# Four row-tiled products for the rows of biases, a later addition on GpSimd, and a new order of all engines in a decoder layer

**Profile.** The page is one execution under the profiler, slowest core; times in us unless marked ns, Lnnn a source line. Parts: engine busy times, 40 slices in busy tenths (PEclk is TensorE's granted clock), DMA queues, the critical chain, the costliest instruction groups (busy, mean ns, idle before and its releaser), DMA issues.

```text
span 223.6 us, 4129 instructions; the slowest of 8 cores (222.6 to 223.6 us)
## 1 busy us (share of the span) xinstructions
PE 211.4 (95%) x1611; PEld 173.1 (77%) x1611; DVE 126.1 (56%) x322; ACT 97.7 (44%) x228; POOL 38.6 (17%) x72
## 2 busy tenths in 40 slices
PE   6999999999999999799899899999999999999991
PEld 6776888988975777456457798697899999999980
DVE  1049551945778877997992574774442625252223
ACT  0745185037587897967898121492201010000000
POOL 8953020421002120212003412000200000000001
PEclk9999999999999999999999999999999999999999
DMA  4999840002599912500001704462700264361001
GB/s 117 228 323 284 213 110 3 1 0 56 136 219 280 302 68 76 205 4 0 3 1 19 265 3 133 148 213 106 248 1 3 57 224 144 141 207 75 3 0 41
DMA packets 9887, 26.05 MB, mean 117 GB/s; under 512 B 1870, under 2 KB 5906, under 8 KB 8332
## 3 DMA queue, kind: packets, MB, share of 16 engines
q1 hardware_dynamic: 9706, 25.40, 38.0%
q10 hardware_dynamic: 162, 0.39, 0.6%
HBM read 23.25 MB, written 0.23 MB: 105 GB/s over the span
## 4 chain that ended last, share of the span: by engine, by line
PE 70%; issue 11%; DVE 9%; ACT 7%; POOL 1%; POOLq 0%
PE psum L1185 34%; PE psum L1568 8%; PE psum L1436 5%; PE psum L1405 4%; PE psum L1358 3%; PE psum L1449 3%; ACT QS L738 3%; PE psum L1210 2%; DVE MX L973 2%; PE psum L1507 2%; PE psum L1194 2%; DVE sel L832 1%; PE psum L1486 1%; DVE SM L1075 1%; PE psum L1419 1%
## 5 line engine op out<-in xcount | busy, mean ns | idle before, releaser
L973 DVE TENSOR_REDUCE MX<-psum 112x1 f32<-112x375 f32 x64 | 33.2, 543 | 9.7 <-PE psum L1405 9.4
L760 ACT ACTIVATE TH<-psum 128x448 f32<-128x448 f32 x16 | 8.7, 543 | 55.6 <-PE psum L1185 55.6
L1157 DVE SCALAR_TENSOR_TENSOR HG<-TH,psum 128x448 f32<-128x448 f32 x16 | 9.9, 620 | 35.0 <-ACT TH L760 35.0
L1185 PE MATMUL psum<-H2T,FF_RAW 128*128 128x112 f32 (+1 forms) x192 | 28.0, 302 | 0.0
L1185 PEld LDWEIGHTS psum<-H2T,FF_RAW 128*128 128x128 f32 x192 | 26.9, 191 | 0.6 <-ACT H2T L803 0.3
L749 ACT ACTIVATE STAGE<-psum 125x448 f32<-125x448 f32 x48 | 23.7, 540 | 4.1 <-PE psum L1436 3.4
L1405 PE MATMUL psum<-KS,QS 128*112 128x376 f32 x64 | 22.9, 399 | 0.8 <-DVE MX L973 0.5
L1436 PE MATMUL psum<-QS,KS 128*125 128x448 f32 x48 | 17.6, 417 | 1.4 <-ACT QS L738 0.9
L1185 PE MATMUL psum<-H2T,LATE_RAW 128*128 128x112 f32 x128 | 15.5, 275 | 0.0
L1405 PEld LDWEIGHTS psum<-KS,QS 128*112 128x112 f32 x64 | 10.7, 176 | 6.0 <-DVE MX L973 3.4
L1185 PEld LDWEIGHTS psum<-H2T,LATE_RAW 128*128 128x128 f32 x128 | 15.2, 192 | 0.2
(11 more groups left out here) (214 smaller groups left out, 390.3 us busy)
## 6 DMA issues: line engine op xcount, KB each, us to landing
FF_RAW<-in_w13P SPq DMA_DIRECT2D x6, 1024.0 KB, 6.8
IN_RAW<-in_w13P SPq DMA_DIRECT2D x3, 1024.0 KB, 6.7
KS<-KHL SPq DMA_DIRECT2D x24, 94.0 KB, 2.7
LATE_RAW<-in_w13P SPq DMA_DIRECT2D x2, 1024.0 KB, 6.4
PD_RAW<-in_e_w2P SPq DMA_DIRECT2D x3, 512.0 KB, 7.9
KV_RAW<-in_e_w2P SPq DMA_DIRECT2D x3, 512.0 KB, 7.5
CTX_RAW<-in_e_w2P SPq DMA_DIRECT2D x3, 512.0 KB, 7.6
FF_RAW<-in_w1T SPq DMA_DIRECT2D x1, 1024.0 KB, 8.9
```

Of the source, the lines that this page charges most:

```text
L760: act.activation(TH[q % 2][:], PM[:, 2 * (q % 2), 0:EC * S], ACT.Tanh, scale=0.5).then_inc(tanh_sb, 1)
L973: dve.tensor_reduce(MX[:, G * g + j:G * g + j + 1], MB[u][c][h % 2][0:S, 0:SK], AX, ALU.max, negate=True).then_inc(mx, 1)
L1157: dve.scalar_tensor_tensor(HG[q % 2][:], TH[q % 2][:], 1.0, gate, ALU.add, ALU.mult).then_inc(hg_sb, 1)
L1185: ins = pe.matmul(o, l, r, start=(t == 0), stop=(t == len(parts) - 1))
```

**Timings so far.**

| | before |
|---|---|
| time, median of 3 runs | 226.7 us (225.33 to 226.83) |
| the profiled execution's own time | 225.35 us |
| its span on the slowest core | 223.6 us (all cores 222.6 to 223.6) |
| granted TensorE clock, by core | 0.995 to 1.0 |
| TensorE matmul busy | 211.4 us (95%) |
| VectorE busy | 126.1 us (56%) |
| ScalarE busy | 97.7 us (44%) |
| GpSimd busy | 38.6 us (17%) |
| records of the filler `idle0.1` | 6, from 43.3 to 43.9 us, median 275 ns |

**Reference program.**

```python
x = layernorm(x + linear_attention_block(x))        # 16 heads, elu features, residual, FFN of 1024 with gelu
x = layernorm(x + differential_cross_attention(x, ctx))
x = layernorm(x + causal_attention_and_experts(x))  # rope, 16 query and 4 key heads, 8 experts, top 2

# the rows of biases and weights that this case is about:
x = residual + attn @ w_out.T + b_out;  x = layernorm(x, gamma, beta)
x = x + gelu(x @ w1.T + b1) @ w2.T + b2
attn = a1 - (exp(sum(lq1 * lk1)) - exp(sum(lq2 * lk2)) + LAMBDA_INIT) * a2
attn = attn * rsqrt(mean(attn * attn) + EPS) * subln_w * (1 - LAMBDA_INIT)
x_cross = attn @ Wp.T + bp
h = x * rsqrt(mean(x * x) + EPS) * ln1_w            # and ln2_w ahead of the experts
```

**Patch.**

1. The 4 rows of biases are loaded to partitions 0, 32, 64 and 96 in place of 0 to 3. Each of the four products takes 32 partitions (the last one 16) in place of 112, and all four are issued in one piece, `rows0`. One signal tells that they are done.
2. GpSimd's addition `acc0` (the experts' accumulator) waits for the normalisation `h2n` in place of its input.
3. VectorE's wait for the six steps of lambda stands ahead of the first use, no longer behind the steps.
4. The fillers `idle0.1` (3 products) and `idle1.0` (2 transposes) are gone; `idle3.0` (4 transposes) is new, ahead of `A.scores0.2`.
5. The lists of all four engines are new. Of each the beginning is shown.

```diff
 TENSOR_ORDER = """
-A.xT A.k rows0 A.q A.v A.kf0 rows1 A.ctxT0 A.ctxT1 A.qf0 A.kv0 A.kv1 A.xk0 A.xk1 B.xT A.at0 A.at1 B.k B.q A.atT B.v A.wo B.kf0
-A.xv0 B.qf0 A.x1T A.xv1 A.h0 A.h1 A.h2 A.h3 A.w2_0 A.w2_1 A.w2_2 A.w2_3 B.kv0 B.kv1 A.xv2 B.at0 B.at1 idle0.1 B.ctxT0 A.x2T B.ctxT1 B.atT
+A.xT A.k A.q rows0 A.v A.kf0 A.qf0 B.xT A.ctxT0 A.ctxT1 B.k A.kv0 A.kv1 B.q B.v A.at0 A.at1 B.kf0 A.atT B.qf0 A.wo A.xk0 A.xk1
+B.kv0 A.x1T B.kv1 A.h0 A.h1 A.h2 A.h3 A.w2_0 A.w2_1 A.w2_2 A.w2_3 B.at0 B.at1 A.xv0 A.xv1 A.xv2 B.atT A.x2T B.wo A.xq0 A.xq1
...
 VECTOR_ORDER = """
-A.xT_sb init A.v_sb A.kf_sb rows1_sb sel A.qf_sb A.kv_sb B.xT_sb A.xk_lo A.den A.rden A.at_sb lam0 lam2 B.v_sb A.sum1 A.stats1
+A.xT_sb init rows1_sb A.v_sb B.xT_sb A.kf_sb A.qf_sb A.kv_sb sel B.v_sb A.den A.rden A.at_sb A.sum1 A.stats1 A.mean1 B.kf_sb
...
 SCALAR_ORDER = """
-pd_sb rows0_sb A.k_sb A.q_sb A.kf_neg A.kf_exp A.ctxT_sb A.qf_neg A.qf_exp A.xk_hi lam1 B.k_sb A.atT_sb B.q_sb B.kf_neg B.kf_exp
+A.k_sb A.q_sb pd_sb rows0_sb A.kf_neg A.kf_exp A.qf_neg A.qf_exp A.ctxT_sb B.k_sb B.q_sb A.atT_sb B.kf_neg B.kf_exp B.qf_neg
...
 GPSIMD_ORDER = """
-A.x_bias B.x_bias A.x_beta A.root1 A.x1_bias A.root2 A.root3 B.x_beta A.x2_bias B.root1 B.x1_bias B.root2 B.root3 B.x2_bias
+A.x_bias B.x_bias A.x_beta A.root1 B.x_beta A.x1_bias A.root2 A.root3 A.x2_bias B.root1 B.x1_bias B.root2 B.root3 B.x2_bias
...
-IDLE = {"idle0.1": 3, "idle1.0": 2}
+IDLE = {"idle3.0": 4}
...
                 yield f"{AB[u]}.acc0"
-                pool.wait_ge(s.x4_sb, u + 1)
+
+                pool.wait_ge(s.h2_sb, u + 1)
                 pool.tensor_tensor(ACC[:, u, :], X1[u][:], X3[u][:], ALU.add).then_inc(causal_root[u], 1)
...
-            act.dma_start(ROWL[0:4, :], io["rows"].rearrange("(k n) -> k n", k=4)).then_inc(rows_loaded, 16)
+            act.dma_start(ROWL[0:3 * Q + 1:Q, :], io["rows"].rearrange("(k n) -> k n", k=4)).then_inc(rows_loaded, 16)
...
                 yield "rows1_sb"
-                dve.wait_ge(rows_ps, 2)
+                dve.wait_ge(rows_ps, 1)
...
-                dve.wait_ge(lam_step, 6)
...
                     yield f"{AB[u]}.diff{h}"
                     settle()
+                    if not u and not h:
+                        dve.wait_ge(lam_step, 6)
...
                 n = N_ROW // 4
+                yield "rows0"
+                pe.wait_ge(rows_loaded, 16)
                 for k in range(4):
-                    if k % 2 == 0:
-                        yield f"rows{k // 2}"
-                        pe.wait_ge(rows_loaded, 16)
-                    ins = product(RB[k][0:S, 0:n], [(ident[0:S, k:k + 1].to_broadcast([S, S]), ROWL)])
-                    if k % 2:
-                        ins.then_inc(rows_ps, 1)
+                    at = slice(Q * k, min(Q * k + Q, S))
+                    first = ident[at, Q * k:Q * k + 1]
+                    ins = product(RB[k][0:S, 0:n], [(first.to_broadcast([at.stop - at.start, S]), ROWL[at, :])])
+                ins.then_inc(rows_ps, 1)
...
-                    if gap == "idle0.1":
-                        for _ in range(times):
-                            product(PM[:, 3, 0:P], [(ident[:], ident[:])])
-                    else:
-                        warm(times)
+                    warm(times)
```

More of the change, by code:

```diff
@@ L136 @@
 TENSOR_ORDER = """
-A.xT A.k rows0 A.q A.v A.kf0 rows1 A.ctxT0 A.ctxT1 A.qf0 A.kv0 A.kv1 A.xk0 A.xk1 B.xT A.at0 A.at1 B.k B.q A.atT B.v A.wo B.kf0
-A.xv0 B.qf0 A.x1T A.xv1 A.h0 A.h1 A.h2 A.h3 A.w2_0 A.w2_1 A.w2_2 A.w2_3 B.kv0 B.kv1 A.xv2 B.at0 B.at1 idle0.1 B.ctxT0 A.x2T B.ctxT1 B.atT
-A.xq0 A.xq1 B.wo B.xk0 A.stack0 B.xk1 B.x1T A.first0.0 A.first0.1 B.h0 A.first0.2 B.h1 B.xv0 A.first0.3 A.first0.4 B.h2 A.first0.5
-A.stack1 A.first0.6 A.first0.7 B.h3 A.first0.8 B.xv1 A.first0.9 A.first0.10 A.turn0.0 B.xv2 A.first0.11 B.w2_0 B.w2_1 A.first0.12
@@ new lines @@
+B.kv0 A.x1T B.kv1 A.h0 A.h1 A.h2 A.h3 A.w2_0 A.w2_1 A.w2_2 A.w2_3 B.at0 B.at1 A.xv0 A.xv1 A.xv2 B.atT A.x2T B.wo A.xq0 A.xq1
+B.ctxT0 B.ctxT1 A.stack0 B.xk0 A.first0.0 A.first0.1 B.x1T B.xk1 B.h0 A.first0.2 A.first0.3 B.h1 B.h2 A.first0.4 A.first0.5 B.xv0
+B.xv1 A.first0.6 A.first0.7 B.xv2 B.h3 A.first0.8 A.first0.9 A.turn0.0 B.w2_0 A.first0.10 A.stack1 A.first0.11 A.first0.12 B.w2_1
+A.first0.13 B.w2_2 A.first0.14 A.first0.15 B.w2_3 A.scores0.0 A.scores0.1 idle3.0 A.scores0.2 A.first1.0 A.first1.1 A.scores0.3
@@ new lines @@
+A.scores0.4 A.scores0.5 A.first1.2 A.turn0.1 A.values0.0 A.first1.3 A.first1.4 B.x2T A.scores0.6 A.first1.5 A.scores0.7 B.xq0
+B.xq1 A.scores0.8 A.first1.6 A.first1.7 A.values0.1 A.scores0.9 A.scores0.10 A.first1.8 B.stack0 A.scores0.11 A.first1.9
+A.first1.10 A.turn1.0 A.values0.2 A.first1.11 A.first1.12 A.values0.3 A.first1.13 A.scores1.0 A.scores1.1 A.first1.14 A.first1.15
+A.scores1.2 A.scores1.3 B.first0.0 B.first0.1 A.scores1.4 A.out0 A.scores1.5 A.turn1.1 B.first0.2 B.first0.3 A.values1.0
@@ new lines @@
+A.scores1.6 A.scores1.7 A.scores1.8 A.values1.1 B.first0.4 B.first0.5 A.scores1.9 A.scores1.10 A.scores1.11 A.values1.2 B.first0.6
+B.first0.7 A.adT0 A.values1.3 B.first0.8 B.first0.9 A.wp0 A.out1 B.turn0.0 B.first0.10 B.first0.11 B.stack1 B.scores0.0
+B.scores0.1 B.first0.12 B.first0.13 B.scores0.2 B.first0.14 B.scores0.3 A.adT1 B.scores0.4 B.first0.15 A.wp1 B.scores0.5 B.turn0.1
+B.first1.0 B.first1.1 B.values0.0 A.h1T B.scores0.6 B.first1.2 B.first1.3 A.cqkv0 A.cqkv1 B.first1.4 B.first1.5 B.scores0.7
@@ new lines @@
+B.first1.6 B.scores0.8 B.values0.1 B.scores0.9 A.kpT A.qpT B.first1.7 B.first1.8 B.scores0.10 B.scores0.11 A.cs0 B.turn1.0
+B.first1.9 A.cs1 A.cs2 B.values0.2 A.cs3 A.cpT0 A.cpT1 B.values0.3 B.first1.10 B.first1.11 B.scores1.0 A.cpT2 B.first1.12 A.cpT3
+B.first1.13 B.first1.14 B.scores1.1 A.cpv0 A.cpv1 B.first1.15 B.scores1.2 B.out0 A.cpvT B.scores1.3 B.scores1.4 A.caT B.scores1.5
+B.turn1.1 A.cwo B.values1.0 B.scores1.6 B.scores1.7 B.scores1.8 B.values1.1 B.scores1.9 B.scores1.10 B.adT0 B.scores1.11 A.h2T
@@ new lines @@
+B.values1.2 B.values1.3 A.lg B.wp0 B.out1 m0.up0 m0.up1 m0.up2 m0.up3 m1.up0 B.adT1 m1.up1 B.wp1 m1.up2 m1.up3 m0.down0 m0.down1
+B.h1T m2.up0 B.cqkv0 B.cqkv1 m2.up1 m2.up2 m2.up3 B.kpT B.qpT m1.down0 B.cs0 B.cs1 m1.down1 B.cs2 B.cs3 B.cpT0 m3.up0 B.cpT1
+m3.up1 B.cpT2 m3.up2 B.cpT3 m3.up3 B.cpv0 B.cpv1 m2.down0 B.cpvT m2.down1 B.caT m4.up0 B.cwo m4.up1 m4.up2 m4.up3 B.h2T m3.down0
+m3.down1 m5.up0 B.lg m5.up1 m4.down0 m4.down1 m6.up2 m6.up3 m5.down0 m5.down1 m7.up0 m7.up1 m6.down0 m6.down1 m8.up2 m8.up3
@@ L163 @@
 VECTOR_ORDER = """
-A.xT_sb init A.v_sb A.kf_sb rows1_sb sel A.qf_sb A.kv_sb B.xT_sb A.xk_lo A.den A.rden A.at_sb lam0 lam2 B.v_sb A.sum1 A.stats1
-A.mean1 A.dev1 A.x1 B.kf_sb B.qf_sb A.sum2 A.stats2 A.mean2 A.dev2 B.kv_sb A.y A.stats3 A.mean3 A.xv_sb B.den A.x2 B.rden B.at_sb
-A.xq_lo B.sum1 B.stats1 B.mean1 B.dev1 B.x1 A.mx0.0 B.xk_lo A.mx0.1 A.mx0.2 A.mx0.3 A.mx0.4 A.mx0.5 A.mx0.6 A.mx0.7 A.hi0.0
-A.max0.0 A.mx0.8 A.mx0.9 A.mx0.10 B.xv_sb A.mx0.11 A.mx0.12 A.mx0.13 A.mx0.14 A.mx0.15 A.hi0.1 B.sum2 B.stats2 A.max0.1 A.mx1.0
@@ L168 @@
[L168 to L179, removed]
@@ L180 @@
-m13.acc1 m15.hg m15.gu m14.acc1 m15.acc1 B.out_mv A.out B.out
+A.xT_sb init rows1_sb A.v_sb B.xT_sb A.kf_sb A.qf_sb A.kv_sb sel B.v_sb A.den A.rden A.at_sb A.sum1 A.stats1 A.mean1 B.kf_sb
+A.dev1 A.x1 lam0 B.qf_sb B.kv_sb A.xk_lo A.sum2 A.stats2 A.mean2 A.dev2 B.den A.y A.stats3 A.mean3 B.rden B.at_sb A.x2 A.xv_sb
+B.sum1 A.xq_lo B.stats1 B.mean1 B.dev1 B.x1 A.mx0.0 A.mx0.1 B.xk_lo A.mx0.2 A.mx0.3 A.mx0.4 A.mx0.5 A.mx0.6 A.mx0.7 A.hi0.0
+A.max0.0 B.xv_sb A.mx0.8 A.mx0.9 A.mx0.10 lam2 A.mx0.11 A.mx0.12 A.mx0.13 A.mx0.14 A.mx0.15 B.sum2 B.stats2 A.hi0.1 B.mean2 B.dev2
@@ new lines @@
+A.max0.1 A.mx1.0 B.y B.stats3 B.mean3 A.mx1.1 A.mx1.2 B.x2 A.mx1.3 A.mx1.4 A.mx1.5 B.xq_lo A.mx1.6 A.mx1.7 A.hi1.0 A.max1.0
+A.mx1.8 A.mx1.9 A.mx1.10 A.mx1.11 A.mx1.12 A.mx1.13 A.mx1.14 A.mx1.15 A.hi1.1 A.max1.1 B.mx0.0 B.mx0.1 A.rec0 A.out0_sb A.diff0
+B.mx0.2 B.mx0.3 A.square0 A.ms0 A.subw0 B.mx0.4 A.adw0 B.mx0.5 B.mx0.6 B.mx0.7 B.hi0.0 B.max0.0 B.mx0.8 B.mx0.9 A.rec1 A.out1_sb
+A.diff1 A.square1 A.ms1 B.mx0.10 B.mx0.11 B.mx0.12 A.subw1 A.adw1 B.mx0.13 B.mx0.14 B.mx0.15 A.sum4 B.hi0.1 A.stats4 B.max0.1
@@ new lines @@
+A.mean4 A.dev4 B.mx1.0 A.h1n B.mx1.1 A.x3 B.mx1.2 B.mx1.3 B.mx1.4 A.cosine B.mx1.5 A.kp A.qp B.mx1.6 A.kpT_sb B.mx1.7 B.hi1.0
+B.max1.0 B.mx1.8 A.cm0 A.cx0 A.cm1 A.cx1 A.cm2 A.cx2 A.cm3 A.cx3 B.mx1.9 B.mx1.10 B.mx1.11 B.mx1.12 B.mx1.13 B.mx1.14 B.mx1.15
+B.rec0 B.hi1.1 B.max1.1 A.rca A.ca B.out0_sb B.diff0 B.square0 B.ms0 A.x4 B.subw0 B.adw0 A.h2n A.lg_sb B.rec1 B.out1_sb B.diff1
+B.square1 B.ms1 B.subw1 B.adw1 m0.hg B.sum4 B.stats4 m0.gu B.mean4 B.dev4 A.lmax B.h1n B.x3 A.gt A.eq A.tie A.ahead m1.hg m1.gu
@@ new lines @@
+A.place A.top A.kept B.cosine B.kp B.qp B.kpT_sb B.cm0 B.cx0 B.cm1 B.cx1 B.cm2 B.cx2 B.cm3 B.cx3 A.total A.rtotal A.weights
+m0.acc0 m2.hg m2.gu m1.acc0 B.rca B.ca B.x4 m3.hg B.h2n m3.gu m2.acc0 m4.hg m4.gu m3.acc0 m5.hg m5.gu m4.acc0 m6.hg m6.gu m7.hg
```

(20 more changed lines are left out.)

**After the run.** Faster: a run takes 1.4% less time than it did.

| | before | after |
|---|---|---|
| time, median of 4 runs | 226.04 us (225.33 to 226.83) | 222.59 us (222.46 to 223.38) |
| ratio, 95% interval | | 0.9863 (0.9829 to 0.9896) |
| span of the cores | 222.6 to 223.6 us | 219.7 to 220.6 us |
| TensorE matmul busy, slowest core | 211.4 us | 208.7 us |
| granted clock, by core | 0.995 to 1.0 | 0.994 to 1.0 |

The kernel is 1.4% faster. On the slowest core the span fell by 3.0 us and TensorE's busy time by 2.7 us, so nearly all of it is work or exposed latency that left TensorE's stream; its idle time fell only from 12.2 to 11.9 us. The medians in the table differ by more, 3.45 us, partly because two of the four executions before were high (226.70 and 226.83 us); the median of 25 later ones is 225.88 us, 3.3 us above the changed kernel.

A forecast was written before the change was run, and what follows sets the result against it. TensorE's stream was taken as the bound where the change acts. The sum was 226.7 - 2.3 (rows' products) - 0.4 (later addition) = 224.0 us, put at 224.4 us for data or maxima arriving no earlier, range 222.2 to 227.0 us.

The forecast's parts named there:

- the overlap of the feature products in pairs: TensorE's feature product: eight records in 1.12 us; four quarter products overlapping likewise take 0.9 to 1.0 us, counted 2.3 us off.
- A shorter stream shortens the kernel, unless a new order opens holes.: Where the change acts, TensorE's stream is the bound, so shortening it shortens the kernel unless the order opens holes.
- TensorE looked full from 5 to 35 us: TensorE's stream was taken as filled from 5 to 35 us, and from 160 us to the experts' end.
- a lower clock in and behind the cross attention: Around the cross attention: VectorE's maxima stall TensorE, fewer fillers, lower granted clock behind; about 229.5 us.
- 0.4 us, once, for sequence A: Normalisation before the experts falls from 0.94 to near 0.5 us; TensorE waited 0.66 us for the first sequence; 0.4 us off.
- The second sequence has expert work over it: At the second sequence's normalisation, expert work lies over it, so the later addition's 0.4 us counts only once.
- each of the two slow the other: Before the experts, GpSimd's addition and the normalisation seem to slow each other; apart, the normalisation takes near 0.5 us.
- gave the order nothing: The new order gets nothing for the holes: it moves the selector's building and query features, and may lose the fillers' saving.
- the fillers at most 0.3 us: On TensorE, six short filler records go and two of another kind come, some 0.3 us off at most.
- the sum began at 226.7 us: The starting time of the whole kernel, 226.7 us, from which 2.3 and 0.4 us were taken.
- 0.4 us were taken off for waits: Part of the gain meets data or VectorE's maxima that arrive no earlier: 224.4 us in place of 224.0 us.
- The strongest counter-case: Cross attention: VectorE's maxima stall TensorE several microseconds longer, lower clock behind; about 229.5 us; slower by over 1%: 0.11.

**Why the prediction was nearly right, and where it was not.**

**The cause.** The kernel went from 226.04 to 222.59 us because the four products that spread the rows of biases take 1.04 us of TensorE's stream where untiled they take 3.25 us at one place (1.78 and 1.80 us at two places before), and because the new order of the first 22 us lets that saving through. The changed kernel with the products untiled took 224.76 us, so that 2.17 us are the tiles' in the new order, and 1.1 us belong to everything else (225.88 us, the median of 25 executions of the kernel before beside it, to 224.76 us). The tiles alone in the kernel before took 227.55 us, 0.7% slower than that kernel: on cores at full clock they changed nothing (median span 223.1 against 223.2 us), and most cores lost clock. With the tiles and only the front of the new order the cores at full clock need 221.4 us. So the tiles are worth 2 us only with an order that has other work where the products stood.

**The size of the tiles.** The prediction counted 2.3 us, from the overlap of the feature products in pairs. It was 2.2 us by the stretch and by the time, in the new order. The reason is the one named: with all four 32-row products on one row group of the array they took 3.33 us at full clock, so it is the overlap of row groups.

**"A shorter stream shortens the kernel, unless a new order opens holes."** This step of the prediction failed. It was the old order that opened holes. TensorE looked full from 5 to 35 us, and was not quite: it already waited 0.53 us, at 21.7 us, for the key-value copy. And the second pair of the rows' products stood between the key features and the key-value products, where TensorE must wait for two passes of ScalarE and one of VectorE. It was cover as much as work. With it gone and nothing moved, TensorE waited 0.86 and 1.09 us on a core at full clock and started its first FFN product 0.15 us earlier. The second wait is for VectorE, which builds the selector for the heads ahead of that copy, in 2.94 us, because GpSimd's additions lie over it; in the new order nothing of GpSimd does, and it takes 1.47 us. The new order puts the query features, B's transposes and B's keys into that gap and builds the selector behind the key-value copy; the first FFN starts 2.2 us earlier (28.9 against 31.1 us, median of the cores).

**The clock.** The prediction feared a lower clock in and behind the cross attention. In the changed kernel the granted clock of every core is 1.00 from 4 to 215 us. It did fall between 11 and 28 us in four of the kernels that I made, to 0.50, for 3 to 7 us on some cores, and three of them were slower than the kernel before for it: their cores that kept the clock have median spans of 222.7 to 223.1 us, no longer than the 223.2 us before. In the fourth, which has the tiles and only the front of the new order, one core lost clock at 93.7 us too, in the cross attention, and 1.2 us by it.

**The addition on GpSimd.** The prediction took 0.4 us, once, for sequence A. The size was right and the place wrong. The normalisation went from 0.94 to 0.48 us. With the early addition put back alone, the kernel took 223.53 us; the stretch up to the first expert product did not change, and the one from there to the products of B's gate grew from 37.05 to 37.50 us. "The second sequence has expert work over it" was the failing step: that work goes through the same VectorE, so that the longer normalisation pushed the experts' `GU` back. Nor does each of the two slow the other: GpSimd's addition took 0.73 us over the normalisation and 0.74 behind it. The Trainium skill, "SBUF — State Buffer", section "SBUF: two separate sides", describes a pair of ports that VectorE and GpSimd share under an exclusive lock, held for a whole instruction by the one that comes first. The trace agrees in direction: GpSimd started 0.07 us earlier, and only VectorE's instruction grew. A full block would have added 0.66 us to it, as an estimate from these rows; 0.45 us is what was measured.

**The new order and the fillers.** The prediction gave the order nothing and the fillers at most 0.3 us. All but the tiles together is worth 1.1 us by the slowest core (225.88 to 224.76 us), and 0.7 us by the median span of the eight cores (223.0 to 222.3 us), on which the spread between the cores has less hold. The addition is 0.45 us of this. The old filler of three products stood in a full stream, and took 0.75 us of it (from 43.26 us to the next record at 44.01); the new four transposes take 0.59 us (62.39 to 62.98 us). The rest, 0.3 to 0.7 us, was not separated.

**The number.** 224.4 us was forecast and 222.59 measured, 1.8 us lower and inside the range of 222.2 to 227.0 us. Of this, 0.7 us are the start: the sum began at 226.7 us, the median of three executions, where four give 226.04. The other 1.15 us are two terms of the gain, 2.3 us forecast and 3.45 measured: the order was put at nothing, and 0.4 us were taken off for waits that the new order does not have. That the tiles' 2.2 us came out as forecast is luck in part: they did so only since the new order, which the prediction put at nothing, has work for the place where the products stood. The strongest counter-case, that VectorE's maxima stall TensorE by several microseconds in the cross attention, shows as 0.36 us more of idle time from 80 to 100 us and 0.26 us less from 100 to 120 us, and no more. It took VectorE's 17.11 busy us of 20 for the maxima; they are 11.32 us of them.

**What to carry to other kernels.**

Products with few rows of contraction that stand together on different row groups cost little more than one of them (1.04 us for four here; one alone is some 0.8 us, an estimate from the 3.33 us of four in a row); on one row group they save nothing. Before a piece is taken out of a full stream, look at what the engine issues next and when its operands come: a piece may be the cover of another engine's latency, and then the order has to change with it. Look at GpSimd too: an addition of its over VectorE's work doubled a step here that TensorE waits for (1.47 to 2.94 us). On eight cores a gain counts only if the slowest core has it, so read the clock and the waits of every core, not of one.

**What the runs showed of the hardware.**

- Four products of 32 rows and 460 columns in float32 (eight records) took 1.04 us on four row groups and 3.33 us on one; the same with 112 rows took 3.25 us.
- With them on one row group the granted clock fell to 0.50 on seven of eight cores while TensorE was busy without a gap (3.00 of 3.00 us). On four row groups and with 112 rows it stayed at 1.00 in the same orders, in the executions profiled. What sets the fall off is not shown.
- In the orders with waits of 0.3 to 1.1 us between 14 and 22 us the clock fell at or behind them on some cores and not on others, and stayed at 0.50 for about 3 to 7 us, though TensorE was busy again. Eight products of the context's keys (records of 376 columns) took 4.80 us then, 2.77 us at full clock.
- GpSimd's additions of 112x256 in float32 lengthen what VectorE does meanwhile: a cast of 32x32 took 0.62 to 0.70 us in place of 0.16, the normalisation of 112x256 took 0.94 us in place of 0.48. GpSimd's own instruction did not grow (0.73 and 0.74 us).
